# A GRU's update gate with its high weights loaded once, ahead of the candidate, and summed by VectorE

## What was changed

High weights of Z meet both parts of h at once, as those of N do, so Z has two columns per sum, and eight matmuls in place of twelve. Z's low weights stand between the two parts of R, its high weights follow, and N comes last. VectorE adds the two columns with a reduction into SBUF, and the sigmoid of z reads that. Both columns are seeded with half the projection, so the projection and bias of Z are halved. Seeding Z no longer waits for the sigmoid.

```diff
+Z_GATE = 1
+        z_sum = sb("z_sum", [P, 8], F32)
-        Z = bZ[:, 0:RING * 8].rearrange("p (s c b) -> p s c b", s=RING, c=NC)
+        Z = bZ[:, 0:RING * 16].rearrange("p (s c b e) -> p s c b e", s=RING, c=NC, e=2)
...
-            def candidate(out_of, wt, parts):
+            def columns(out_of, wt, g, parts):
                 for c in range(NC):
                     for k in range(NC):
-                        mm = e.matmul(out_of(c), wt[:, k, 2 * D + c * P:2 * D + (c + 1) * P],
+                        mm = e.matmul(out_of(c), wt[:, k, g * D + c * P:g * D + (c + 1) * P],
                                       h16[:, parts, 12 * k + 2:12 * k + 12:3], start=False, stop=False, skip_group_check=True)
                 return mm
 
             def gru(n):
+
                 slot = n % RING
+                both = lambda sums: lambda c: sums[:, slot, c, :, 0:2].rearrange("p b e -> p e b")
+                high = lambda sums: lambda c: sums[:, slot, c, :, 0]
                 e.wait_ge(S["h_hi"], n + 1)
                 gate(bR, slot, 0, (whh_hi, whh_lo), 0)
-                candidate(lambda c: N[:, slot, c, :, 0], whh_lo, 0)
+                columns(high(Z), whh_lo, Z_GATE, 0)
                 e.wait_ge(S["h_lo"], n + 1)
                 gate(bR, slot, 0, (whh_hi,), 1).then_inc(S["r_ready"], 1)
-                candidate(lambda c: N[:, slot, c, :, 0:2].rearrange("p b e -> p e b"), whh_hi, slice(0, 2)).then_inc(S["n_ready"], 1)
-                gate(bZ, slot, 1, (whh_hi, whh_lo), 0)
-                gate(bZ, slot, 1, (whh_hi,), 1).then_inc(S["z_ready"], 1)
+                columns(both(Z), whh_hi, Z_GATE, slice(0, 2)).then_inc(S["z_ready"], 1)
+                columns(high(N), whh_lo, 2, 0)
+                columns(both(N), whh_hi, 2, slice(0, 2)).then_inc(S["n_ready"], 1)
...
-                e.wait_ge(S["z_ready"], n)
-                e.activation(h_mul[:, :, 2], flat(Z[:, slot, :, :]), ACT.Sigmoid, scale=1 / WS).then_inc(S["z_done"], 1)
+                e.wait_ge(S["z_summed"], n)
+                e.activation(h_mul[:, :, 2], z_sum[:, :], ACT.Sigmoid, scale=1 / WS).then_inc(S["z_done"], 1)
                 e.wait_ge(S["n_summed"], n)
...
             def gru(t):
                 n, slot, nxt, s = t + 1, t % RING, (t + 1) % RING, t % STEPS
                 if s % 8 == 0 and t > 8:
                     e.wait_ge(S["hist_done"], t // 8 - 1)
+                e.wait_ge(S["z_ready"], n)
+                e.tensor_reduce(z_sum[:, :], Z[:, slot].rearrange("p c b e -> p (c b) e"), X, ALU.add).then_inc(S["z_summed"], 1)
                 e.wait_ge(S["r_done"], n)
                 e.wait_ge(S["n_ready"], n)
                 e.tensor_tensor_scan(flat(n_sum[:, :, :]), flat(n_mul[:, :, :]), N[:, slot].rearrange("p c b e -> p (c b e)"),
...
                     if s % 8 == 2:
-                        e.wait_ge(S["z_done"], n)
                         ins = seed(2, t + 6)
```

More of the change, by code:

```diff
@@ L335, in adaln_kernel @@
             setup zero banks_set x_low ld_w0 ld_w1 ld_x0 b_scaled pw_set whh_high h0_high whh_split
-            r_ready n_ready z_ready r_done z_done n_summed n_done h_hi h_full h_lo hist_done
+            r_ready n_ready z_ready r_done z_done z_summed n_summed n_done h_hi h_full h_lo hist_done
             q_abs q_pe q_step q_tern
@@ L690, in _ @@
             e.activation(wh[:, :, 384:768], wf[:, :, 384:768], ACT.Copy).then_inc(S["w_hi"], 1)
-            e.wait_ge(S["b_scaled"], 2)
+            e.wait_ge(S["b_scaled"], 3)
             def projected(g, m6):
@@ L699, in projected @@
                 e.activation(dst, gi_banks[q % 4][:, 0:GROUP].rearrange("p (s b) -> p s b", b=NB),
-                             ACT.Identity, scale=WS, bias=bsc[:, 0, m6:m6 + 1]).then_inc(S["gi_ev"], 1)
+                             ACT.Identity, scale=WS / 2 if m6 // NC == Z_GATE else WS, bias=bsc[:, 0, m6:m6 + 1]).then_inc(S["gi_ev"], 1)
             for m6 in range(6):
@@ L846, in _ @@
             e.tensor_tensor(bsc[:, 0, 0:4], bsc[:, 0, 0:4], bsc[:, 1, 0:4], ALU.add).then_inc(S["b_scaled"], 1)
+            e.wait_ge(S["b_scaled"], 2)
+            e.tensor_scalar(bsc[:, 0, 2:4], bsc[:, 0, 2:4], 0.5, None, ALU.mult).then_inc(S["b_scaled"], 1)
             e.wait_ge(S["h0_high"], 1)
@@ L871, in seed @@
                                          tmpl[:, :, :].rearrange("p (a f) e -> p a f e", a=1).broadcast_to([P, 8, 8, 2]))
-                return e.tensor_copy(Z[:, r:r + 8].rearrange("p s c b -> p s (c b)"), src[:, o:o + 8, 8:16])
+                return e.tensor_copy(Z[:, r:r + 8].rearrange("p s c b e -> p s (c b) e"),
+                                     src[:, o:o + 8, 8:16].rearrange("p s (a d) -> p s a d", d=1).broadcast_to([P, 8, 8, 2]))
             seed(0, 0)
-            seed(1, 0).then_inc(S["h_hi"], 1)
-            seed(2, 0).then_inc(S["h_lo"], 1)
+            seed(2, 0).then_inc(S["h_hi"], 1)
+            seed(1, 0).then_inc(S["h_lo"], 1)
             def gru(t):
```

## The program it belongs to

```python
gi = x @ W_ih + b_ih
gh = h @ W_hh + b_hh
i_r, i_z, i_n = jnp.split(gi, 3, axis=-1)
h_r, h_z, h_n = jnp.split(gh, 3, axis=-1)
r = jax.nn.sigmoid(i_r + h_r)
z = jax.nn.sigmoid(i_z + h_z)
n = jnp.tanh(i_n + r * h_n)
h_new = (1.0 - z) * n + z * h
```

## Baseline

| what | value |
|---|---|
| median of 3 runs | 595.85 us (595.79 to 598.74) |
| the profiled execution's own time | 597.17 us |
| its span | 595.3 us |
| TensorE busy | 546.9 us (92%) |
| VectorE busy | 404.0 us (68%) |
| ScalarE busy | 265.1 us (45%) |
| chain that ended last: TensorE / VectorE / ScalarE | 74% / 11% / 6% |
| 90 to 120 us: TensorE busy, granted clock | 20.41 of 30 us, 0.50 |
| 200 to 300 us: TensorE busy, granted clock | 99.25 of 100 us, 1.00 |
| 200 to 480 us: scans of n that found VectorE idle for the sigmoid of r | 52 of 152 |
| 200 to 300 us: VectorE busy | 77.25 of 100 us |

### Its profile

How to read it: one execution, slowest core, us unless ns; L and a number is a source line. 1 busy time by engine, 2 the same in 40 slices (tenths; PEclk the granted TensorE clock), 3 DMA queues, 4 the chain that set the end, 5 groups by cost and what they waited for, 6 DMA issues and landing times.

```text
span 595.3 us, 25751 instructions
## 1 busy us (share of the span) xinstructions
PE 546.9 (92%) x10438; PEld 507.9 (85%) x10438; DVE 404.0 (68%) x1774; ACT 265.1 (45%) x1223; POOL 210.4 (35%) x404
## 2 busy tenths in 40 slices
PE   7899997687779999999999999999999999879996
PEld 5799886565669999999999999999999998778995
DVE  4666756657655687778777768777777676454654
ACT  4455555455433454454444544544444434222332
POOL 0344445654611243224132323241334235332332
PEclk8655555555558999999999999999999999779999
DMA  8234343232200212001101020012020111102321
GB/s 324 99 92 143 126 155 89 82 91 68 76 7 2 39 40 73 21 30 34 53 3 58 29 64 31 30 29 65 4 57 21 40 44 47 28 0 56 88 57 34
DMA packets 26791, 36.16 MB, mean 61 GB/s; under 512 B 4848, under 2 KB 19376, under 8 KB 26544
## 3 DMA queue, kind: packets, MB, share of 16 engines
q1 hardware_dynamic: 26240, 33.72, 18.9%
q10 hardware_dynamic: 432, 0.79, 0.4%
HBM read 30.63 MB, written 3.87 MB: 58 GB/s over the span
## 4 chain that ended last, share of the span: by engine, by line
PE 74%; DVE 11%; ACT 6%; issue 4%; DMA 2%; POOL 2%; SPq 1%; POOLq 0%; DVEq 0%; ACTq 0%
PE bM L627 18%; PE bR L523 15%; PE bZ L523 13%; PE bO L647 9%; PE bN L531 8%; PE bM L505 4%; DVE h L904 3%; PE bA L573 2%; DVE act L1068 2%; DVE act L1071 2%; DVE act L1076 2%; ACT h_mul L710 2%; ACT steps L713 1%; PE bO L505 1%; ACT act L784 1%
## 5 line engine op out<-in xcount | busy, mean ns | idle before, releaser
L523 PE MATMUL bR<-h,whh_hi 128*128 128x16 f16 x2048 | 149.5, 175 | 30.1 <-DVE h L904 28.1
L627 PE MATMUL bM<-xc_hi,w13s 128*128 128x256 f32 x800 | 173.4, 297 | 0.3 <-DVE act L1071 0.3
L523 PEld LDWEIGHTS bR<-h,whh_hi 128*128 128x128 f16 x2048 | 110.7, 99 | 54.7 <-DVE h L904 42.7
L1209 POOL TENSOR_TENSOR act_lo<-act,act_hi 128x256 fp32r<-128x256 f32 x100 | 74.1, 742 | 169.9 <-ACT act_hi L779 77.7
L627 PEld LDWEIGHTS bM<-xc_hi,w13s 128*128 128x128 f32 x800 | 127.7, 196 | 1.2 <-DVE act L1071 0.5
L708 ACT ACTIVATE n_mul<-bR 128x8 f32<-128x8 f32 x256 | 46.5, 182 | 168.7 <-PE bR L523 168.5
L523 PE MATMUL bZ<-h,whh_hi 128*128 128x16 f16 x2048 | 117.5, 172 | 0.0
L627 PE MATMUL bM<-xc_lo,w13s 128*128 128x256 f32 x400 | 100.7, 295 | 2.5 <-POOL xc_lo L1200 2.5
L523 PEld LDWEIGHTS bZ<-h,whh_hi 128*128 128x128 f16 x2048 | 98.6, 98 | 0.0
L904 DVE TENSOR_TENSOR_SCAN h<-h_mul,steps 128x24 f16<-128x24 f32 x256 | 58.4, 228 | 56.5 <-ACT steps L713 56.1
L884 DVE TENSOR_TENSOR_SCAN n_sum<-n_mul,bN 128x24 f32<-128x24 f32 x256 | 51.4, 201 | 55.1 <-ACT n_mul L708 51.6
(11 more groups left out here) (185 smaller groups left out, 1081.3 us busy)
## 6 DMA issues: line engine op xcount, KB each, us to landing
stage<-in_w SPq DMA_DIRECT2D x37, 256.0 KB, 2.7
wt<-c_scratch SPq DMA_DIRECT2D x80, 64.0 KB, 2.7
gi_scratch<-gis SPq DMA_DIRECT2D x7, 384.0 KB, 3.3
gi<-gi_scratch SPq DMA_DIRECT2D x7, 384.0 KB, 3.5
wt<-c_scratch SPq DMA_DIRECT2D x16, 112.0 KB, 2.8
wt<-c_scratch SPq DMA_DIRECT2D x16, 96.0 KB, 2.8
wgf<-in_wgT SPq DMA_DIRECT2D x1, 1408.0 KB, 9.9
wt<-c_scratch SPq DMA_DIRECT2D x16, 80.0 KB, 2.4
```

Of the source, the lines that this page charges most:

```text
L523: mm = e.matmul(wide(sums, slot, c), wt[:, k, g * D + c * P:g * D + (c + 1) * P], h16[:, part, 12 * k + 2:12 * k + 12:3].rearrange("p (w b ...
L627: mm = e.matmul(bM[c % 3][:, 256 * g:256 * g + 256], w13s[:, f, low, g, i % NC, :], xp[:, xb, i % NC, :], start=(i == 0), stop=(i == 5))
L1209: e.tensor_tensor(act_lo[:, c % 2, :], act[:, c % 3, :], act_hi[:, c % 2, :].bitcast(F32), ALU.subtract).then_inc(S["m_lo"], 1)
```

## Measured

Run time went up by 1.5%.

The changed kernel takes 606.72 us (606.08 to 607.18, five runs) against 596.73 us of the kernel before in runs beside it: a ratio of 1.0151, with a 95% interval of 1.0128 to 1.0175. The profiled execution took 607.18 us with a span of 605.3 us.

The account below looks back on a forecast made before the run. The recurrence was taken to bound the kernel up to about 170 us, TensorE from 200 to 480. About 6 us lost early against 3 to 5 kept later made about 2 us lost: 598 us, range 587 to 607.

Parts of the forecast that it names:

- Slower, about 598 us: Whole kernel: about 2 us lost in all, 598 us; chance of slower by over 0.5% 0.43, within 0.5% 0.25.
- The late candidate delays the scan by 0.08 us: Each step's recurrence: 28 matmuls end about 0.93 us after the first starts, so scan of n, tanh and h come 0.08 later.
- Some 85 steps bound by the recurrence lose about 6 us: Up to about 170 us, where the recurrence sets the pace: the later scan costs about 6 us over some 85 steps.
- The long stretch keeps 3 to 5 us of its 17: 200 to 480 us, 152 steps: TensorE's step could fall from 1.84 to 1.73 us, but the recurrence is about 1.75.
- VectorE's sum costs 0.17 us of VectorE and lengthens the way to h in most steps: In front of the scan, 200 to 480 us: an estimated 0.17 us more; only 52 of 152 scans found VectorE idle.
- The other side, TensorE's lag absorbs the later scan and 589 us result: Fast stretch: TensorE's lag behind h hides the later scan, 13 of 17 us stay; faster by over 0.5% had chance 0.32.
- Nothing changes after step 256: After the recurrence's 256 steps: the rest of the kernel was expected to take the same time.

## Afterwards

### Why the prediction was close on the recurrence and wrong on the long stretch

**The main cause.** The candidate's sums are complete after 28 of the step's matmuls in place of 20, and everything that follows them (scan of n, tanh, scan of h) is one chain. Moving only the candidate's last four matmuls behind eight of the update gate's, in the kernel before, took 597.1 to 605.6 us (6.3 us of it in the first 90 steps), while the whole change took 596.7 to 606.7; the ratios are equal (1.0152 and 1.0151). The change's other two parts nearly cancel once the candidate is late. In 85 steps of the long stretch with the clock granted in full, the late candidate with all its matmuls took 158.5 us. Four matmuls fewer, with a sigmoid of z that reads only one of the two columns, made it 155.6, and VectorE's sum of both columns made it 157.9. With the candidate first the four matmuls bring more: without the sum, reading one column, the kernel took 584.0 us, 13.2 less than before. With the candidate last the same kernel took 604.6 us (600.1 to 608.3). So the loss is the late candidate's, and what is left of the saving pays for little more than the sum. How much sum and saving are worth over the whole kernel stays open, as the runs without the sum got a lower clock than the changed kernel.

**Slower, about 598 us.** The direction was right. The time lies inside the range of 587 to 607 by only 0.3 us, which is luck. The size was not right: about 2 us of loss were forecast, and 10.0 us measured.

**The late candidate delays the scan by 0.08 us.** The mechanism was right, the term was too small. From the first matmul to the scan it went from 0.85 to 1.02 us, 0.17 later. The prediction set the end of the 28 matmuls, 0.93 us, against the start of the scan before, and left out the 0.09 us from the last matmul to the scan. Of this 0.05 us came back: tanh had started 0.08 us after the scan's end, behind the sigmoid of z, and now starts 0.03 us after it. The net is 0.12 us at tanh, and 0.11 us in a step (1.67 to 1.78).

**Some 85 steps bound by the recurrence lose about 6 us.** The first 90 steps lost 6.2. The sum agrees, though by two errors that cancel: from step 60 to 90 the median step rose by 0.12 us (1.66 to 1.78), more than the 0.08 forecast, but over all 90 steps the mean loss is 0.07, as not every step lost so much.

**The long stretch keeps 3 to 5 us of its 17.** This is the step that failed. Steps 110 to 255 lost 4.5 us. The prediction put TensorE's mean step of 1.73 us beside a recurrence of about 1.75 and took the two to leave a small gain. But the steps aren't alike: before, 22 of the 145 were shorter than 1.70 us, and the new shortest step of 1.73 us lengthened all of those; others could not gain, as the next h was not there (the reset gate's matmuls waited 9.1 us from 200 to 480 us, 2.3 before). Nor were there 17 us to keep: with the candidate first and no sum, four matmuls fewer gave back 7.0 us in these steps. The late candidate alone lost 2.7 us there and a dummy sum alone 1.9. About 1 us of the 4.5 may be the clock's, which was granted at 0.94 from 220 to 250 us in the profiled execution and at 1.00 before.

**VectorE's sum costs 0.17 us of VectorE and lengthens the way to h in most steps.** The sum measures 170 ns. On the path it was worth less than that on the mean: taking it out of the changed kernel, so that the sigmoid of z read PSUM again, freed 2.3 us over 85 steps of the long stretch at full clock, 0.03 us each, and a dummy sum of the same size, added to the kernel before, made it only 2.1 us slower. In single steps the changed kernel's sum is on the path in full: near 300 us the sum (0.17 us), the sigmoid of z that waits for it, tanh and the scan of h follow each other while TensorE waits.

**The other side, TensorE's lag absorbs the later scan and 589 us result.** It did not happen. The matmuls of the reset gate, which had waited 2.3 us in all from 200 to 480 us, waited 9.1 us, 7.4 of them for h. A time below 589, 584.0 us, came only with the candidate back in front and the sum left out.

**Nothing changes after step 256.** From the last h to the end the kernel took 111.9 us and now takes 110.7, so this held.

### What to carry to other kernels

Inside a recurrence, order TensorE's sums by the length of what follows each one: the candidate has a scan and tanh behind it, the update gate only a sigmoid, and here completing the candidate eight matmuls later cost more than four saved matmuls could bring (some 17 to 21 us against some 13, each without the sum). Read a new order from the end of the last matmul to the start of its reader, with that gap included, in the shortest step of the trace. The trace of this kernel suggests one more check: a saving on an engine that is 99% busy counts only if the loop through the other engines is shorter than the new step by as much, in each step and not on the mean.

### What the hardware showed that was not expected

The small matmuls take nearly the same slot at both granted clocks and at all three widths. In the kernel before, twelve with 16 columns took 0.33 us in the chain at a granted clock of 0.50 (1.2 GHz) and 0.31 us at 1.00 (2.4 GHz); four with 4, 8 or 16 columns took 0.10 to 0.11 us at either. Its chain at 1.00, with 4, 16, 8 and again 16 columns:

```profile
301.58 0.10 PE bN L531 x4
301.68 0.11 PE bR L523 x4
301.78 0.10 PE bN L531 x4
301.89 0.31 PE bZ L523 x12
```

So sending both parts of h through one load of the weights saves a whole matmul, and the wider one costs nothing more. The Trainium skill, "TensorE: Matmul & The Clock Gate", section "Back-to-back issue gap", gives about 25 ns as the floor for up to 64 columns at the full clock; the trace agrees there (0.31 us / 12 = 26 ns), and at half the clock it shows some 27 ns (0.33 us / 12).

The sigmoid of z takes 213 ns when it reads the sum from SBUF, and 181 to 182 ns when it reads the same number of elements from PSUM. The Trainium skill, "VectorE: DVE Perf Modes", section "The TRN2 errata — SBUF-src ops pay a fixed extra latency per instruction", has ScalarE at 224 cycles plus the elements from SBUF and 172 from PSUM, at 1.2 GHz. That is an estimated 43 ns by that page; the traces agree in the direction and show 32 ns.
